# The sum of bias and key mask in the heads: from GpSimd to VectorE, one head ahead

## The chip, the cores and the metric

The kernel runs on one core of a Trainium2 chip. Its engines work side by side, each through its own list of instructions: TensorE (matrix products, PE in the profile, with its weight loads as PEld), VectorE (DVE), ScalarE (ACT), GpSimd (POOL) and SyncE (SP, which only issues DMAs here). They wait for each other by semaphores. The metric is the time of one execution in device microseconds (us), as a median of several runs.

## What is computed

A gated cross-attention layer and a feed-forward layer behind it, for two sequences. The change touches the attention alone:

```python
q = (layernorm(x) @ Wq).reshape(b, lq, h, dh)      # b = 2, lq = 512, h = 32, dh = 128
k = (ctx @ Wk).reshape(b, lk, h, dh)               # lk = 1024
v = (ctx @ Wv).reshape(b, lk, h, dh)
score = einsum('bqhd,bkhd->bhqk', q, k) / sqrt(dh) + position_bias
score = where(mask, score, -inf)
probs = softmax(score)
y = einsum('bhqk,bkhd->bqhd', probs, v).reshape(b, lq, h * dh) @ Wo
x = x + tanh(g_xattn) * y
```

With these inputs few keys are unmasked, and the kernel finds at run time a window of 160 keys for each sequence that holds them all. Of its three ways (`tight`, `paired`, `general`) the trace shows the tight one, `attend_tight`, and only this is changed.

## The kernel before

**Number format.** Matrix products run on split numbers: each operand is a high part (ScalarE's `copy` to a rounded format) and a low part (VectorE's `less`: source minus high part), and a product is three passes. So each tile that goes to TensorE has one step of ScalarE and then one of VectorE ("split").

**A head.** A head has eight tiles of 128 queries (four for each sequence, `T` = 8) by 160 keys (`KW`). `run_tight` writes the 32 heads out one behind the other on each engine. TensorE's order in head g is: scores of tiles 0 to 7, with V's projection between them; K's projection of head g + 1; the turning of V and of the probabilities (`turn_v`, `turn_p`); the first half of Q's projection for g + 1; the product of probabilities and V (`pv`); the second half of Q's projection. The scores of tile t wait from t = 4 on until VectorE has taken those of tile t - 4 out of their bank (`score_sb`).

**VectorE in a head.** For each tile `add_low` (line 1563) adds the low part of the scores to `bias_n`, and `score` (line 1557) adds the high part, negates and finds the maximum. ScalarE's exponential follows. `share_p` divides by the sums (lines 1569 to 1576). Behind that come the splits of K, V, the turned probabilities, `wv`, the first half of Q (`kq(g + 1, 1)`), the head's output (`out_n`) and the weights `wk` and `wq` of head g + 2. The second half of Q (`kq(g, 2)`) is split between the first two `add_low` of the next head.

**Bias and mask.** `bias_n` holds one head's bias, a tile of 128 by 160 for each t. SyncE loads tile t of head g + 1 as soon as `score(g, t)` is done. `hide_n` (bf16) holds a large negative number where a key is masked. GpSimd adds the two (line 1078), and counts `bias_masked`, for which `add_low` waits.

**GpSimd.** Its order in head g is: the eight adds of bias and mask of head g, and, for odd g from 3 on, `sum_left((g - 3) // 2)`, five adds of 384 columns (lines 1095 to 1099) over the outputs of heads g - 3 and g - 2. These sums need only the output of head g - 2 (`oT_hi`) and the room in `left_sum`; SyncE stores them at the end of the even head behind. The sixteenth sum stands behind the last head.

**The lead-in.** Ahead of head 0's scores x's second half is turned by TensorE in eight groups (`lead_group(14)` to `lead_group(21)`), each copied by ScalarE and split by VectorE; the scores of tiles 2 and 3 wait for the last of these splits.

Of the kernel before, what the change touches and what calls it, by code (L numbers as in the profile page):

```python
# [32 lines left out]
ALU = mybir.AluOpType  # L33
# [12 lines left out]
DMA = 16  # L46
# [9 lines left out]
def program(nc, x, ctx_in, bias, mask, g_xattn, g_ffn, Wq, Wk, Wv, Wo, ffn_Wq, ffn_Wr, ffn_keys, ffn_values,  # L56
# [6 lines left out]
    QT = S // P  # L63
# [6 lines left out]
    T = B * QT  # L70
# [60 lines left out]
    def part(where, kb, of):  # L131

        assert int((kb + of) * KB) <= where[1]
        return where[0] + int(kb * KB), int(of * KB)
# [45 lines left out]
    hide_n = at("hide_n", part(HIDE, 4, 3), [P, T, KW], BF16)  # L180
    kT_n = at("kT_n", part(KQ_K, 0, 3), [P, 2, TC], F32R)
    v_n = at("v_n", part(VV, 0, 4), [P, 2, VT_TILES, DH], F32R)
    bias_n = at("bias_n", (VV[0] + 4 * KB, 5 * KB), [P, T, KW])
# [35 lines left out]
    first, end, reach, quarters = (found[:, 3 * B * NG + 4 * B + n * B:3 * B * NG + 4 * B + (n + 1) * B] for n in range(4))  # L219
# [51 lines left out]
    with ExitStack() as stack:  # L271
# [114 lines left out]
        def sem(name):  # L386
            return stack.enter_context(nc.semaphore(name))
# [5 lines left out]
        bias_in = [sem(f"bias_in{i}") for i in range(T)]  # L393
        bias_masked = sem("bias_masked")
# [15 lines left out]
        hide_done = sem("hide_done")  # L410
# [127 lines left out]
        for n in range(2):  # L538
            order.append(("wvu", [(wvu_in[:, c, :], P) for c in range(4 * n, 4 * n + 4)],
                          lambda p, n=n: wvuT[:, p, n * BANK:(n + 1) * BANK], VB, True))  # L540
# [16 lines left out]
        for n in range(2):  # L557
            order_n.append(("wvu_twice", [(wvu_twice[:, c, :, :].rearrange("p k v -> p (k v)"), P) for c in range(4 * n, 4 * n + 4)],
                            lambda p, n=n: wvuT_n[:, p, n * BANK:(n + 1) * BANK], P, True))
# [485 lines left out]
        def _(pool):  # L1045
# [21 lines left out]
            def attend_tight():  # L1067
                def weight_n(m, h):
                    pool.wait_ge(weight_hi[m], h + 1)
                    into = split_into(m, h)  # L1070
                    nc.gpsimd.tensor_tensor(into[:, LO, :], raw_n[m], into[:, HI, :].bitcast(F32), ALU.subtract).then_inc(weight_lo[m], 1)

                def head(g, first, last):
                    for n in range(T):
                        if first:
                            pool.wait_ge(hide_done, 1)
                        pool.wait_ge(bias_in[n], DMA * (g + 1))
                        nc.gpsimd.tensor_tensor(bias_n[:, n, :], bias_n[:, n, :], hide_n[:, n, :],  # L1078
                                                ALU.add).then_inc(bias_masked, 1)
                    if first:  # L1080
                        weight_n("k", 1)
                        weight_n("q", 1)
                    if g % 2 and g >= 3:
                        sum_left((g - 3) // 2)

                def sum_left(pair):

                    even, odd, into = oT_f[2 * pair % 3], oT_f[(2 * pair + 1) % 3], left_sum[pair == PAIRS - 1]
                    pool.wait_ge(oT_hi, 4 * pair + 4)
                    if pair == PAIRS - 1:  # L1090
                        pool.wait_ge(p_turned, TT * H)
                    elif pair:
                        pool.wait_ge(left_sum_out, DMA * pair)
                    top, low = slice(0, BLOCK), slice(BLOCK, 2 * BLOCK)
                    nc.gpsimd.tensor_tensor(into[:, 0, :], even[:, top], odd[:, low], ALU.add)
                    nc.gpsimd.tensor_tensor(into[:, 1, :], even[:, top], odd[:, top], ALU.add)
                    nc.gpsimd.tensor_tensor(into[:, 2, :], odd[:, top], odd[:, low], ALU.subtract)
                    nc.gpsimd.tensor_tensor(into[:, 3, :], even[:, low], even[:, top], ALU.subtract)
                    nc.gpsimd.tensor_tensor(into[:, 4, :], even[:, low], odd[:, low], ALU.add).then_inc(left_summed, 1)

                weight_n("v", 0)
                run_tight(head)
                sum_left(PAIRS - 1)

                def late(n, ins):

                    ins.then_inc(late_gate, 1)
                    pool.wait_ge(late_gate, n)

                s = lambda i: token[:, i, LATE]  # L1110
                pool.wait_ge(late_ready, 1)
                pool.wait_ge(act_step, n_mark["sig1"])
                late(1, nc.gpsimd.tensor_scalar(s(V1), s(SIG), 1.25, 1.25, ALU.mult, ALU.add))  # L1113
                late(2, nc.gpsimd.tensor_tensor(s(U), s(NORM), s(V1), ALU.add))
                late(3, nc.gpsimd.tensor_scalar(s(U), s(U), 0.0, 5.0, ALU.max, ALU.min))
                late(4, nc.gpsimd.tensor_scalar(s(U), s(U), -TAU_LOW, 1.0 / (TAU_HIGH - TAU_LOW), ALU.add, ALU.mult))
                late(5, nc.gpsimd.tensor_scalar(s(U), s(U), 0.0, 1.0, ALU.max, ALU.min))
                late(6, nc.gpsimd.tensor_scalar(s(V2), s(U), scal[:, W1:W1 + 1], scal[:, GBIAS:GBIAS + 1], ALU.mult, ALU.add))
                pool.wait_ge(act_step, n_mark["gate1"])
                late(7, nc.gpsimd.tensor_scalar(s(V3), s(GATE), 0.5, 0.5, ALU.mult, ALU.add))  # L1120
                late(8, nc.gpsimd.tensor_scalar(s(V1), s(V3), EARLY_EXIT, None, ALU.is_ge))
                late(9, nc.gpsimd.tensor_tensor(s(V1), s(V1), s(V3), ALU.mult))
                pool.wait_ge(late_ready, 2)
                late(10, nc.gpsimd.tensor_tensor(s(V1), s(V1), s(R0), ALU.mult))
                late(11, nc.gpsimd.tensor_scalar(s(COEF), s(V1), scal[:, TG_F:TG_F + 1], None, ALU.mult))
# [44 lines left out]
        def _(dve):  # L1170
            V = nc.vector
# [63 lines left out]
            def lead_group(k):  # L1235
                dve.wait_ge(start_hi, k + 1)
                dst = start_dst_n(k)
                less(dst[:, LO], start_src_n(k), dst[:, HI]).then_inc(start_lo, 1)
# [300 lines left out]
            def attend_tight():  # L1539
                count[0], norms[0] = INIT_STEPS, STATS_STEPS + RSTD_STEPS  # L1540

                def kq(g, part_, nth=None):
                    dve.wait_ge(kq_hi, 3 * g + (part_ if nth is None else nth) + 1)
                    if part_ == 0:
                        ins = less(kT_n[:, LO, :], proj_ps[0][:, 0:TC], kT_n[:, HI, :])
                    else:
                        cols = slice((part_ - 1) * S, part_ * S)
                        ins = less(qT_p[:, LO, cols], proj_ps[part_ % 2][:, :], qT_p[:, HI, cols], SCALE)
                    ins.then_inc(kq_lo, 1)

                def score(g, t):
                    if t == 0:
# [4 lines left out]
                    V.tensor_tensor_reduce(probs_tile(t), SCORE_BANKS[t % 4][:, 0:KW], bias_n[:, t, :], -1.0, NO_SCORE,  # L1557
                                           ALU.add, ALU.min, negmax_p[:, t:t + 1]).then_inc(score_sb, 1)

                def add_low(g, t):  # L1560
                    dve.wait_ge(score_done, T * g + t + 1)
                    dve.wait_ge(bias_masked, T * g + t + 1)
                    V.tensor_tensor(bias_n[:, t, :], SCORE_BANKS[t % 4][:, KW:2 * KW], bias_n[:, t, :], ALU.add).then_inc(low_added, 1)  # L1563
# [30 lines left out]
                def out_n(g):  # L1594
                    dve.wait_ge(oT_hi, 2 * g + 2)
                    less(oT_n[:, LO, :], PV_BANKS[1][:, HALF:], oT_n[:, HI, :]).then_inc(oT_lo, 1)

                def weight_n(m, h):
                    if h < H:
                        dve.wait_ge(weight_hi[m], h + 1)  # L1600
                        into = split_into(m, h)
                        less(into[:, LO, :], raw_n[m], into[:, HI, :]).then_inc(weight_lo[m], 1)

                def head(g, first, last):
                    add_low(g, QT if first else 0)
                    for t in range(QT if first else 0, T):
                        if t + 1 < T:
                            if t == 0:
                                kq(g, 2)
                            add_low(g, t + 1)  # L1610
                        score(g, t)
                        if t == 5:
                            share_p(g, 0)
                    share_p(g, 1)

                    if not last:
                        kq(g + 1, 0)
                    v_all(g)
                    for n in range(TT):
                        pT_tile(g, n)  # L1620
                    weight_n("v", g + 1)
                    if last:
                        cut_low(1)
                    if not last:
                        kq(g + 1, 1)
                    out_n(g)
                    weight_n("k", g + 2)
                    weight_n("q", g + 2)
                    if g == H - 2:
                        cut_step(0)  # L1630
                        cut_sums(1)
# [16 lines left out]
                kq(0, 0, 1)  # L1648
                for k in range(14, 22):
                    lead_group(k)  # L1650
                add_low(0, 0)
                for t in range(QT):
                    if t + 1 < QT:
# [2008 lines left out]
```

## Time and profile before

| | us |
|---|---|
| Median of 3 runs | 1222.13 (1220.4 to 1222.62) |
| The profiled execution | 1218.35 |
| Its span, first to last instruction | 1216.5 |
| TensorE busy in it | 1171.3 (96%) |
| VectorE busy | 883.1 (73%) |
| ScalarE busy | 638.4 (52%) |
| GpSimd busy | 244.6 (20%) |

The heads run from about 50 to 800 us, and the rest are the output projection and the feed-forward layer. TensorE is busy nearly all the time, so what counts for the other engines is whether TensorE waits for them at some place, and not their busy time. In a timeline row the first number is the start, the second the duration, and a bracket tells how long the engine had been idle and which work it had waited for. A duration reaches from issue to end, so that adjacent instructions of one engine overlap a little.

### The profile page before, as it was taken

The page shows a single profiled execution, that of the slowest core. Times are in us where ns is not written, and L with a number is a line of the kernel's source. Part 1 is how long each engine was busy: PE and PEld are TensorE (multiplying, and loading weights), DVE is VectorE, ACT ScalarE, POOL GpSimd, SP SyncE. Part 2 cuts the span into 40 slices and gives each one's busy share as a digit, 9 for nine tenths or more (in the row PEclk, how much of TensorE's full clock was granted, in tenths as well). Part 3 has the DMA queues.
Part 4 walks back from the last instruction along what each step waited for, and adds up shares of the span by engine and source line. Part 5 has one row for each costly group of instructions (what it writes and reads, how often), then busy time and mean ns, then how long its engine had stood idle before and what let it go on. Part 6 is the DMA issues. An engine that isn't in the chain of part 4 may idle for free.

```text
span 1216.5 us, 19688 instructions
## 1 busy us (share of the span) xinstructions
PE 1171.3 (96%) x6319; PEld 1019.8 (84%) x6319; DVE 883.1 (73%) x2005; ACT 638.4 (52%) x1370; POOL 244.6 (20%) x360
## 2 busy tenths in 40 slices
PE   3999999999999999999999999989999999899986
PEld 3888998898899889889988988968888888778865
DVE  6776776777677777767767776786887988836366
ACT  5655565555555555555555555564453544535553
POOL 1413243143133232331431331320000000000000
PEclk9999999999999999999999999999999999999999
DMA  8345544553553454445435535599867866745513
GB/s 271 100 124 152 140 128 114 164 144 90 157 167 98 139 154 123 127 141 147 133 107 163 149 93 154 192 305 345 297 217 263 282 235 196 250 157 180 184 61 141
DMA packets 194867, 206.36 MB, mean 170 GB/s; under 512 B 15490, under 2 KB 161924, under 8 KB 194628
## 3 DMA queue, kind: packets, MB, share of 16 engines
q1 hardware_dynamic: 194756, 205.03, 54.0%
q8 instruction: 52, 0.85, 0.3%
q14 instruction: 59, 0.48, 0.1%
HBM read 170.38 MB, written 34.60 MB: 168 GB/s over the span
## 4 chain that ended last, share of the span: by engine, by line
PE 88%; DVE 7%; ACT 2%; issue 1%; DMA 1%; SPq 0%; DVEq 0%; ACTq 0%
PE proj_ps L2437 29%; PE turn_ps L2071 10%; PE proj_ps L2071 8%; PE turn_ps L2578 5%; PE score_ps L2578 4%; PE proj_ps L2578 3%; PE score_ps L2057 3%; PE turn_ps L2057 2%; PE out_ps L2484 2%; PE score_ps L2638 2%; PE head_ps L2578 2%; PE out_ps L2578 2%; PE head_ps L2484 2%; PE score_ps L2458 2%; PE proj_ps L2596 2%; PE head_ps L2596 2%
## 5 line engine op out<-in xcount | busy, mean ns | idle before, releaser
L1078 POOL TENSOR_TENSOR bias_n<-bias_n,hide_n 128x160 f32<-128x160 f32 x256 | 137.0, 558 | 509.8 <-DMA bias_n<-in_fside_Bx32xSxS_dram 504.5
L2437 PE MATMUL proj_ps<-xnT_p,wq 128*128 128x512 f32 x768 | 181.5, 392 | 1.5 <-DVE xnT_p L1198 1.5
L2437 PE MATMUL proj_ps<-xnT_p,wq_odd 128*128 128x512 f32 x768 | 181.2, 391 | 0.0
L2437 PEld LDWEIGHTS proj_ps<-xnT_p,wq 128*128 128x128 f32 x768 | 142.9, 188 | 30.8 <-DVE xnT_p L1198 1.7
L3230 ACT ACTIVATE probs_n<-probs_n,row 128x160 f32<-128x160 f32 x256 | 109.4, 427 | 111.3 <-DVE row L1557 108.3
L2437 PEld LDWEIGHTS proj_ps<-xnT_p,wq_odd 128*128 128x128 f32 x768 | 143.0, 188 | 29.2
L2071 PE MATMUL turn_ps<-ctxT_n,wv 128*128 128x320 f32 x768 | 163.8, 322 | 0.0
L2939 ACT ACTIVATE qT_p<-proj_ps 128x512 fp32r<-128x512 f32 x64 | 38.2, 598 | 186.9 <-PE proj_ps L2437 186.9
L2071 PE MATMUL proj_ps<-ctxT_n,wk 128*128 128x320 f32 x768 | 118.0, 309 | 0.0
L2071 PEld LDWEIGHTS turn_ps<-ctxT_n,wv 128*128 128x128 f32 x768 | 114.3, 189 | 0.0
L2071 PEld LDWEIGHTS proj_ps<-ctxT_n,wk 128*128 128x128 f32 x768 | 113.9, 188 | 0.3 <-DVE ctxT_n L1198 0.3
L2939 ACT ACTIVATE left<-left_in 128x768 fp32r<-128x768 f32 (+1 forms) x64 | 48.8, 763 | 81.4 <-PE turn_ps L2578 28.4
L1563 DVE TENSOR_TENSOR bias_n<-score_ps,bias_n 128x160 f32<-128x160 f32 x128 | 41.1, 322 | 58.9 <-PE score_ps L2459 50.4
L1199 DVE SCALAR_TENSOR_TENSOR qT_p<-proj_ps,qT_p 128x512 fp32r<-128x512 f32 x64 | 44.3, 692 | 54.4 <-ACT qT_p L2939 51.7
L2939 ACT ACTIVATE right<-right_in 128x512 fp32r<-128x512 f32 x112 | 66.2, 624 | 27.5 <-DVE right_in L1678 25.0
L1113 POOL TENSOR_SCALAR token<-token 128x2 f32<-128x2 f32 x1 | 0.2, 191 | 393.9 <-ACT token L3393 393.9
L1198 DVE TENSOR_TENSOR wo_n<-wo_in,wo_n 128x1024 fp32r<-128x1024 f32 x32 | 39.0, 1221 | 55.1 <-ACT wo_n L2939 55.1
L2578 PE MATMUL score_ps<-right,left 128*128 128x512 f32 x288 | 73.4, 391 | 1.9 <-DVE right L1198 1.9
L1198 DVE TENSOR_TENSOR left<-left_in,left 128x768 fp32r<-128x768 f32 (+1 forms) x64 | 55.4, 866 | 27.1 <-ACT left L2939 27.1
L2578 PE MATMUL turn_ps<-right,left 128*128 128x512 f32 x288 | 74.2, 395 | 0.6 <-DVE right L1198 0.6
L1198 DVE TENSOR_TENSOR right<-right_in,right 128x1024 fp32r<-128x1024 f32 (+1 forms) x64 | 70.5, 1101 | 2.4 <-ACT right L2939 0.4
L1198 DVE TENSOR_TENSOR pT_n<-turn_ps,pT_n 64x512 fp32r<-64x512 f32 (+1 forms) x96 | 65.9, 686 | 1.5
(344 smaller groups left out, 2372.2 us busy)
## 6 DMA issues: line engine op xcount, KB each, us to landing
right_in<-in_L_xattn_Wo_dram SPq DMA_DIRECT2D x48, 512.0 KB, 4.8
bias_n<-in_fside_Bx32xSxS_dram SPq DMA_DIRECT2D x256, 80.0 KB, 2.2
left_in<-left_dram SPq DMA_DIRECT2D x48, 384.0 KB, 3.8
raw<-in_L_xattn_Wq_dram SPq DMA_DIRECT2D x32, 512.0 KB, 5.8
raw<-in_L_xattn_Wk_dram SPq DMA_DIRECT2D x32, 512.0 KB, 4.8
raw_v<-in_L_xattn_Wv_dram SPq DMA_DIRECT2D x32, 512.0 KB, 4.2
wo_in<-in_L_xattn_Wo_dram SPq DMA_DIRECT2D x32, 512.0 KB, 3.5
left_dram<-left_sum SPq DMA_DIRECT2D x16, 960.0 KB, 4.7
```

Source lines behind the costliest of these rows:

```text
L1078: nc.gpsimd.tensor_tensor(bias_n[:, n, :], bias_n[:, n, :], hide_n[:, n, :], ALU.add).then_inc(bias_masked, 1)
L1198: return V.tensor_tensor(dst, src, hi.bitcast(F32), ALU.subtract)
L1199: return V.scalar_tensor_tensor(out=dst, in0=src, scalar=scale, in1=hi.bitcast(F32), op0=ALU.mult, op1=ALU.subtract)
L1563: V.tensor_tensor(bias_n[:, t, :], SCORE_BANKS[t % 4][:, KW:2 * KW], bias_n[:, t, :], ALU.add).then_inc(low_added, 1)
L2057: last = pe.transpose(dst[:, n * P:n * P + rows], blk, ident[0:rows, 0:rows])
L2071: return pe.matmul(dst[:, 0:cols.stop - cols.start], w[m][:, a, c * DH:(c + 1) * DH], src[:, b, c, cols], start=(n == 0), stop=(n == 3 * N ...
L2437: return pe.matmul(dst[:, 0:cols.stop - cols.start], weights[:, a, c * DH:(c + 1) * DH], src[:, b, c, cols], start=(n == 0), stop=(n == 3 ...
L2484: mm = pe.matmul(PV_BANKS[n // 2][:, :], v_n[:, a, 3 * (n // 2), :], pT_n[:, n, h, :], start=(n == 0 and (a, h) == PASSES[0]), stop=(n == ...
L2578: mm = pe.matmul(TURNS_OF[c], left[at_][:, a, a_at, i * P:(i + 1) * P], right[at_][:, b, b_at, :], start=(pair == 0 and k == 0), stop=(pai ...
L2596: mm = pe.matmul(ACC[j], oT_in[k % 4][:, a, t * P:(t + 1) * P], wo[k % 3][:, b, n * BANK:(n + 1) * BANK], start=(k == 0 and i == 0), stop= ...
L2939: return A.activation(dst, src, ACT.Copy, scale=scale)
L3230: A.activation(probs_tile(t), probs_tile(t), ACT.Exp, bias=negmax_p[:, t:t + 1], scale=-1.0, accum_out=rowsum_p[:, t:t + 1]).then_inc(exp_ ...
```

## The change

The eight adds of bias and mask leave GpSimd's head and are issued by VectorE as `mask_bias(g, t)`, with the same operands and semaphores. For head 0 one stands behind each of the eight splits of the lead-in. For head g + 1 they are issued in head g: tiles 0 to 3 behind the split of Q's first half and ahead of `out_n`, tiles 4 to 7 behind the splits of wk and wq, ahead of the next head's first `add_low`.

```diff
@@ GpSimd, attend_tight @@
                 def head(g, first, last):
-                    for n in range(T):
-                        if first:
-                            pool.wait_ge(hide_done, 1)
-                        pool.wait_ge(bias_in[n], DMA * (g + 1))
-                        nc.gpsimd.tensor_tensor(bias_n[:, n, :], bias_n[:, n, :], hide_n[:, n, :],
-                                                ALU.add).then_inc(bias_masked, 1)
                     if first:
                         weight_n("k", 1)
                         weight_n("q", 1)
@@ VectorE, attend_tight @@
+                def mask_bias(g, t):
+                    if g == 0:
+                        dve.wait_ge(hide_done, 1)
+                    dve.wait_ge(bias_in[t], DMA * (g + 1))
+                    V.tensor_tensor(bias_n[:, t, :], bias_n[:, t, :], hide_n[:, t, :], ALU.add).then_inc(bias_masked, 1)
+
...
                     if not last:
                         kq(g + 1, 1)
+                        for t in range(QT):
+                            mask_bias(g + 1, t)
                     out_n(g)
                     weight_n("k", g + 2)
                     weight_n("q", g + 2)
+                    if not last:
+                        for t in range(QT, T):
+                            mask_bias(g + 1, t)
...
                 for k in range(14, 22):
                     lead_group(k)
+                    mask_bias(0, k - 14)
```

The order on VectorE at a head boundary, from the split of Q's first half to that of its second half in the next head, before (`L1199` is Q's split, `L1563` the low add):

```order
L1199 SCALAR_TENSOR_TENSOR qT_p<-proj_ps,qT_p 128x512 [waits kq_hi]
L1198 TENSOR_TENSOR oT_n<-out_ps,oT_n 128x256 [waits oT_hi]
L1198 TENSOR_TENSOR wk<-raw,wk 128x1024 [waits weight_hi_k]
L1198 TENSOR_TENSOR wq<-raw,wq 128x1024 [waits weight_hi_q]
L1563 TENSOR_TENSOR bias_n<-score_ps,bias_n 128x160 [waits bias_masked,score_done]
L1199 SCALAR_TENSOR_TENSOR qT_p<-proj_ps,qT_p 128x512 [waits kq_hi]
```

Nothing stands between Q's split and `out_n`, nor between wq and the low add. The same place now, up to the low add, which follows the last row:

```order
L1193 SCALAR_TENSOR_TENSOR qT_p<-proj_ps,qT_p 128x512 [waits kq_hi]
L1558 TENSOR_TENSOR bias_n<-bias_n,hide_n 128x160 [waits bias_in0]
L1558 TENSOR_TENSOR bias_n<-bias_n,hide_n 128x160 [waits bias_in1]
L1558 TENSOR_TENSOR bias_n<-bias_n,hide_n 128x160 [waits bias_in2]
L1558 TENSOR_TENSOR bias_n<-bias_n,hide_n 128x160 [waits bias_in3]
L1192 TENSOR_TENSOR oT_n<-out_ps,oT_n 128x256 [waits oT_hi]
L1192 TENSOR_TENSOR wk<-raw,wk 128x1024 [waits weight_hi_k]
L1192 TENSOR_TENSOR wq<-raw,wq 128x1024 [waits weight_hi_q]
L1558 TENSOR_TENSOR bias_n<-bias_n,hide_n 128x160 [waits bias_in4]
L1558 TENSOR_TENSOR bias_n<-bias_n,hide_n 128x160 [waits bias_in5]
L1558 TENSOR_TENSOR bias_n<-bias_n,hide_n 128x160 [waits bias_in6]
L1558 TENSOR_TENSOR bias_n<-bias_n,hide_n 128x160 [waits bias_in7]
```

Eight adds have come in, four at each of two places; the steps around them keep their order, and only their line numbers move.

The order on GpSimd from the first sum (heads 0 and 1) to the third, before:

```order
L1078 TENSOR_TENSOR bias_n<-bias_n,hide_n 128x160 x24
L1095 TENSOR_TENSOR left_sum_100<-oT_f_96,oT_f_97 128x384
L1096 TENSOR_TENSOR left_sum_100<-oT_f_96,oT_f_97 128x384
L1097 TENSOR_TENSOR left_sum_100<-oT_f_97 128x384
L1098 TENSOR_TENSOR left_sum_100<-oT_f_96 128x384
L1099 TENSOR_TENSOR left_sum_100<-oT_f_96,oT_f_97 128x384
L1078 TENSOR_TENSOR bias_n<-bias_n,hide_n 128x160 x16
L1095 TENSOR_TENSOR left_sum_100<-oT_f_98,oT_f_96 128x384
```

The sums stand behind 24 mask adds (heads 1 to 3) and then behind 16 each. The same place now:

```order
L1089 TENSOR_TENSOR left_sum_100<-oT_f_96,oT_f_97 128x384 [waits oT_hi]
L1090 TENSOR_TENSOR left_sum_100<-oT_f_96,oT_f_97 128x384
L1091 TENSOR_TENSOR left_sum_100<-oT_f_97 128x384
L1092 TENSOR_TENSOR left_sum_100<-oT_f_96 128x384
L1093 TENSOR_TENSOR left_sum_100<-oT_f_96,oT_f_97 128x384
L1089 TENSOR_TENSOR left_sum_100<-oT_f_98,oT_f_96 128x384 [waits left_sum_out,oT_hi]
```

The sums are all that GpSimd has left in the heads, each waiting directly for the output of its two heads.

## Rows read from the trace of the kernel before

**Rows 1.** Stretches: PE, PEld, DVE, ACT, POOL busy (instructions), PEclk, DMA share, GB/s.
```profile
60.00:790.00 730.00, 729.53 (x4187) 657.53 (x4186) 531.97 (x1417) 402.39 (x984) 216.41 (x317) 1.00 0.48 137
```

**Rows 2.** TensorE's weight loads' waits, 60 to 790 us: total, times, longest.
```profile
PEld turn_ps L2057 <- DVE probs_n L1576: 1.7, 7, 0.4
PEld score_ps L2057 <- ACT vT L2939: 1.1, 4, 0.4
```

**Rows 3.** Chain that ended last, K's projection: start us, us, what.
```profile
80.00 3.52 PE proj_ps L2071 x24
...
743.57 3.52 PE proj_ps L2071 x24
...
767.17 3.52 PE proj_ps L2071 x24
```

**Rows 4.** Timeline, head boundary: start us, us, engine, line, operation [idle before].
```profile
282.97 0.42 DVE L1198 TENSOR_TENSOR oT_n<-out_ps,oT_n 128x256 fp32r<-128x256 f32 x1 [1.18 <-ACT oT_n L2939]
...
283.92 1.23 DVE L1198 TENSOR_TENSOR wk<-raw,wk 128x1024 fp32r<-128x1024 f32 x1 [0.52 <-ACT wk L2939]
285.06 1.22 DVE L1198 TENSOR_TENSOR wq_odd<-raw,wq_odd 128x1024 fp32r<-128x1024 f32 x1
...
287.94 0.32 DVE L1563 TENSOR_TENSOR bias_n<-score_ps,bias_n 128x160 f32<-128x160 f32 x1 [1.66 <-PE score_ps L2459]
...
288.35 0.69 DVE L1199 SCALAR_TENSOR_TENSOR qT_p<-proj_ps,qT_p 128x512 fp32r<-128x512 f32 x1
...
288.96 0.31 DVE L1563 TENSOR_TENSOR bias_n<-score_ps,bias_n 128x160 f32<-128x160 f32 x1
...
289.19 0.32 DVE L1557 CUSTOM_DVE_ANT_0 probs_n<-score_ps,bias_n 128x160 f32<-128x160 f32 x1
289.43 0.08 DVE L1557 DVE_READ_ACCUMULATOR2_ANT row<- 128x1 f32 x1
...
290.32 0.31 PE L2458 MATMUL score_ps<-kT_n,qT_p 128*128 128x320 f32 x1
```

**Rows 5.** Timeline 15 us later: GpSimd's first sum add.
```profile
298.27 1.02 POOL L1095 TENSOR_TENSOR left_sum<-oT_f,oT_f 128x384 f32<-128x384 f32 x1
```

**Rows 6.** Timeline, sixteenth sum: VectorE and GpSimd together, then VectorE alone.
```profile
803.36 1.47 POOL L1097 TENSOR_TENSOR left_sum<-oT_f 128x384 f32<-128x384 f32 x1
...
805.30 1.77 DVE L1198 TENSOR_TENSOR left<-left_in,left 128x768 fp32r<-128x768 f32 x1
807.00 2.03 DVE L1198 TENSOR_TENSOR right<-right_in,right 128x1024 fp32r<-128x1024 f32 x1
...
810.15 0.95 DVE L1198 TENSOR_TENSOR left<-left_in,left 128x768 fp32r<-128x768 f32 x1
811.02 1.21 DVE L1198 TENSOR_TENSOR right<-right_in,right 128x1024 fp32r<-128x1024 f32 x1
```

**Rows 7.** Timeline, lead-in: VectorE's splits, TensorE behind them.
```profile
40.59 0.69 DVE L1198 TENSOR_TENSOR xnT_p<-proj_ps,xnT_p 128x512 fp32r<-128x512 f32 x1
...
42.76 0.69 DVE L1198 TENSOR_TENSOR xnT_p<-out_ps,xnT_p 128x512 fp32r<-128x512 f32 x1 [0.19 <-ACT xnT_p L2939]
...
46.00 0.68 DVE L1198 TENSOR_TENSOR xnT_p<-out_ps,xnT_p 128x512 fp32r<-128x512 f32 x1
...
46.74 0.41 PE L2458 MATMUL turn_ps<-kT_n,qT_p 128*128 128x320 f32 x1 [1.09 <-DVE xnT_p L1198]
```

**Rows 8.** Timeline: the normalising step with and without GpSimd masking.
```profile
293.15 2.56 POOL L1078 TENSOR_TENSOR bias_n<-bias_n,hide_n 128x160 f32<-128x160 f32 x4 [0.29 <-DMA bias_n<-in_fside_Bx32xSxS_dram]
293.48 0.98 DVE L1576 TENSOR_TENSOR probs_n<-probs_n,row 128x512 f32<-128x512 f32 x1
...
296.70 0.68 DVE L1576 TENSOR_TENSOR probs_n<-probs_n,row 128x512 f32<-128x512 f32 x1
```

**Rows 9.** Stretches, one with idle TensorE.
```profile
1036.00:1040.00 4.00, 2.86 (x12) 2.17 (x12) 3.77 (x10) 3.27 (x6) 0.00 (x0) 1.00 0.57 190
```

**Rows 10.** Timeline ahead of the last head's scores, VectorE.
```profile
784.01 1.28 DVE L1678 TENSOR_TENSOR right_in<-right_in 128x512 f32<-128x512 f32 x2
```

## The prediction

> **What bounds the kernel now.** I read the stretch table first, then the waits, the chain, and last the timeline of one head boundary. From 60 to 790 us, where the heads run, TensorE is busy 729.53 of 730.00 us [rows 1]. VectorE is busy 531.97 us there and GpSimd 216.41 us, so both have idle time, and neither is the bound on average. What little TensorE waits for in the heads comes at one place, the turning of V and of the probabilities behind K's projection: 1.7 us for VectorE's normalised probabilities, 1.1 us for ScalarE's copy of V [rows 2]. The chain gives the same from outside: K's projection starts at 80.00 us and, 29 heads later, at 767.17 us [rows 3], which is 23.70 us a head. An undisturbed head takes 23.60 (from 743.57 to 767.17 [rows 3]), so all waiting of these 29 heads together is 687.17 - 29 x 23.60 = 2.8 us. The change can give back no more than that, whatever it frees; it can lose much more, since each stall of TensorE inside a head is paid in full.
>
> **The head boundary.** [Rows 4] is one, a boundary behind an odd head. VectorE is idle for 1.18 us until ScalarE has copied the head output, starts `oT_n` on it at 282.97, then splits wk and wq (1.23 and 1.22 us), then is idle for 1.66 us until the first scores. TensorE starts the scores of tile 4 at 290.32, and these need VectorE to be done with tile 0, which it is at 289.51 (289.43 + 0.08). So VectorE is 0.8 us ahead of what TensorE asks for.
>
> **Part 1: eight more adds on VectorE.** No row shows this add on VectorE. Its operands lie in SBUF. Rows with two SBUF inputs give 0.95 us for 768 columns and 1.21 for 1024 [rows 6], so 1.02 ns a column; 160 columns are 0.95 - 608 x 0.00102 = 0.33 us long. The nearest row of the same size, a score add with one input in PSUM, steps to the next instruction in 0.23 us (288.96 to 289.19 [rows 4]). I take 0.24 us each. Four take 0.96 us of the 1.18 us ahead of `oT_n`, and four take 0.96 us of the 1.66 us ahead of the scores. Both sets fit, with 0.2 and 0.7 us to spare, and cost nothing as long as GpSimd is quiet. The bias has been there long before: it is loaded during the head's own scores, behind which it is not read until the next boundary.
>
> **Part 2: GpSimd's adds go.** VectorE's normalising step over 512 columns takes 0.98 us at 293.48, with GpSimd masking from 293.15 on, and 0.68 us at 296.70, without [rows 8]. That 0.30 us is what makes VectorE late for TensorE at the turning. With no masking on GpSimd this goes, and with it nearly all of the 2.8 us: -2.8.
>
> **Part 3: what moves on GpSimd.** This is the term that decides. The five adds of `sum_left` stand behind the eight mask adds in GpSimd's order and start at 298.27 [rows 5], because the masks wait for their bias. What they really need, the output of the odd head, was there by 282.97. Once the masks are gone, they start at about 282.98, 15 us earlier, right under VectorE's wk, wq and the four new adds. This happens behind odd heads alone: 15 times (the sixteenth sum already starts at once today).
>
> What such an overlap costs is in the trace, at that sixteenth sum. A GpSimd add there lasts 1.47 us where the plain one at 298.27 lasts 1.02 [rows 5], and VectorE's adjacent steps 1.77 and 2.03 us [rows 6]. The same two VectorE steps a few us later, with GpSimd done, last 0.95 and 1.21 [rows 6]. So each step of VectorE with both inputs in SBUF lets one GpSimd add go first, and that costs it 0.82 us (1.77 - 0.95, 2.03 - 1.21). Laid out on [rows 4]: the first sum add runs from 282.98 to 284.0 beside `oT_n`, which reads PSUM, and wk (283.92) gets in about as it ends. Then they take turns: second add, wq, third, mask 4, fourth, mask 5, fifth, masks 6 and 7. That is four waits of 0.82, or 3.28 us.
>
> VectorE's four masks would end their turn at 285.06 + 1.14 + 0.96 = 287.16 (1.14 is wk's start to wq's); with the waits it is 290.44. From there to the end of score tile 0 it needs 0.24 (low add), 0.61 (Q's low part, 288.35 to 288.96), 0.23 and 0.32, that is 1.40 us, and TensorE starts 0.06 us behind a release (VectorE ends at 46.68, TensorE starts at 46.74 [rows 7]). So tile 4's scores start at 291.90 rather than 290.32: a stall of about 1.57 us. Afterwards VectorE needs 0.47 us a tile (0.24 + 0.23) and TensorE more, with a piece of V's projection between two tiles, so VectorE catches up and there is no second stall, but TensorE has no idle time to get the 1.57 back. 15 x 1.57 = +23.6. In general the stall for n waits is 0.82n - 1.71: nothing for two, 0.75 for three, 1.57 for four, 2.4 for five. Bounds: 0 and 2.4 us a boundary, so 0 to +36.
>
> The Trainium skill (SBUF — State Buffer, Who interferes with whom) says that a VectorE instruction with two SBUF inputs and a GpSimd instruction that reads SBUF block each other in turn of issue, for the whole instruction. The trace agrees in kind and shows 0.82 us where the whole sum add is 1.02 us; by the whole 1.02 the stall would be 2.4 us.
>
> **Part 4: the lead-in.** Eight adds go between the eight splits of x's second half. TensorE waits 1.09 us for the last split, at 46.74 [rows 7], so delays there are paid. The first split starts at 40.59 and the last at 46.00, seven steps in 5.41 us, some of them with VectorE idle (0.19 us ahead of 42.76 [rows 7]). A 512-wide step takes 0.61 us when nothing is waited for (as in [rows 4]), and 0.85 with an add: the last split then starts at 40.59 + 7 x 0.85 = 46.54. +0.5, between 0.2 (idle time absorbs more) and 1.9 (seven adds of 0.24 and their waits hide nowhere).
>
> **Part 5: the last boundary.** Ahead of head 31 VectorE has extra steps until 785.29 [rows 10] and no gap, so the four adds make it 0.96 us later; the 0.8 us it is ahead covers most. +0.1.
>
> **The sum.** The profiled execution took 1218.35 us: its span 1216.5 and 1.85 around it. 1218.35 - 2.8 + 23.6 + 0.5 + 0.1 = 1239.75, or +21.4. On the median of 1222.13, which lies 3.8 above the profiled execution, that is 1243.5 us.
>
> **Rivals.** First, the gaps hold and there is no quarrel: VectorE's back-to-back steps keep GpSimd out, or let it in twice at most. Then only -2.8 + 0.6 is left, 1219.9 us. For it speaks that the sums can wait (today they start 15 us later without harm) and nothing obliges them to win; against it speak the turns taken in [rows 6], where no VectorE step got ahead twice. It is the outcome of the advice in the Trainium skill (GPSIMD Engine Reference, Engine selection) to put elementwise adds on VectorE. Chance 0.13.
>
> Second, the masks are so short that the next one asks before GpSimd is back, so that only three waits fall in: 15 x 0.75 - 2.2 = +9.1, 1231 us. Chance 0.13.
>
> Third, the stalls bring TensorE's clock down. Its granted clock is 1.00 in the heads [rows 1]. From 1036 to 1040 us TensorE was busy for 2.86 of 4.00 us and kept 1.00 [rows 9], so I give 0.04 to it; half clock for some 3 us behind each stall would add 15 x 1.5, giving about 1266 us.
>
> Fourth, five waits in place of four (the first sum also catches wk): 15 x 2.4 - 2.2 = +33.8, 1256 us. Chance 0.05. My forecast has the remaining 0.65.
>
> **The numbers.** A measurement of this kernel tells some 0.2%, 2.4 us, from no change. The no-quarrel case lies just at that edge and splits between faster (0.07) and same (0.06); all others are slower, 0.87. The range reaches from the three-wait case to a stall of 2.0 us: 1229 to 1250.
>
> **What would show it.** In the changed kernel's trace: the first sum add right behind the odd head's `oT_n`; wq and some masks there at 2.0 and 1.1 us instead of 1.22 and 0.33; TensorE idle some 1.5 us, put down to VectorE's score step, ahead of tile 4, in heads 2, 4, ..., 30 and in no odd one; K-projection starts 25.2 and 23.6 us apart by turns; the normalising step at 0.68 throughout. If sums and masks overlap at their plain lengths, the forecast is wrong and the first rival holds.

## The result and the profile after

| | before | after |
|---|---|---|
| Median, runs side by side on one chip | 1221.27 us (1220.17 to 1222.62, 4 runs) | 1242.56 us (1241.73 to 1243.4, 4 runs) |
| Ratio after / before, 95% interval | | 1.0181 [1.0163, 1.0199] |
| Profiled execution | 1218.35 us | 1242.81 us |
| Its span | 1216.5 us | 1241.0 us |

The change makes the kernel 21.3 us slower. First the page's busy times and GpSimd's slices of the span:

```profile
PE 1174.2 (95%) x6319; PEld 1021.7 (82%) x6319; DVE 970.6 (78%) x2261; ACT 635.9 (51%) x1370; POOL 127.8 (10%) x104
...
POOL 1202202202012022021020120220000000000000
```

GpSimd's work has halved (244.6 to 127.8 us), and VectorE has 87 us more. TensorE does the same work in both (1171.3 and 1174.2 us), so most of the 24.5 us that the span grew is time in which it waits. Busy times of VectorE and GpSimd include waiting for each other: in sums_late below, the same instructions take 928.8 and 95.4 us. The stretch table of the heads, with the columns of [rows 1], and then the waits of TensorE and of its weight loads (total, times, longest), which answer to [rows 2]:

```profile
60.00:815.00 755.00, 732.52 (x4199) 659.62 (x4198) 617.82 (x1672) 401.83 (x993) 105.95 (x75) 1.00 0.46 133
```

```profile
PE score_ps L2464 <- DVE row L1551: 22.1, 15, 1.5
PE score_ps L2063 <- ACT vT L2945: 0.4, 1, 0.4
...
PEld score_ps L2464 <- DVE qT_p L1193: 25.6, 15, 1.7
PEld score_ps L2063 <- ACT vT L2945: 0.7, 1, 0.7
```

TensorE is busy 732.52 of 755.00 us, at a granted clock of 1.00. What is missing is one wait, 15 times over: the scores of a tile (L2464) for VectorE's score step (L1551). The waits for the normalised probabilities in [rows 2] are gone. The timeline of one such boundary, VectorE first; it answers to [rows 4]:

```profile
290.41 0.42 DVE L1192 TENSOR_TENSOR oT_n<-out_ps,oT_n 128x256 fp32r<-128x256 f32 x1 [0.24 <-ACT oT_n L2945]
291.36 1.22 DVE L1192 TENSOR_TENSOR wk<-raw,wk 128x1024 fp32r<-128x1024 f32 x1 [0.52 <-ACT wk L2945]
292.50 2.03 DVE L1192 TENSOR_TENSOR wq_odd<-raw,wq_odd 128x1024 fp32r<-128x1024 f32 x1
294.46 3.48 DVE L1558 TENSOR_TENSOR bias_n<-bias_n,hide_n 128x160 f32<-128x160 f32 x4
297.87 0.31 DVE L1563 TENSOR_TENSOR bias_n<-score_ps,bias_n 128x160 f32<-128x160 f32 x1
...
299.17 0.07 DVE L1551 DVE_READ_ACCUMULATOR2_ANT row<- 128x1 f32 x1
```

GpSimd at the same place, which answers to [rows 5]:

```profile
290.46 1.02 POOL L1089 TENSOR_TENSOR left_sum<-oT_f,oT_f 128x384 f32<-128x384 f32 x1 [41.84 <-ACT oT_n L2945]
291.43 2.03 POOL L1090 TENSOR_TENSOR left_sum<-oT_f,oT_f 128x384 f32<-128x384 f32 x1
293.42 1.99 POOL L1091 TENSOR_TENSOR left_sum<-oT_f 128x384 f32<-128x384 f32 x1
295.37 1.09 POOL L1092 TENSOR_TENSOR left_sum<-oT_f 128x384 f32<-128x384 f32 x1
296.43 1.09 POOL L1093 TENSOR_TENSOR left_sum<-oT_f,oT_f 128x384 f32<-128x384 f32 x1
```

And TensorE:

```profile
297.06 0.31 PE L2464 MATMUL head_ps<-kT_n,qT_p 128*128 128x320 f32 x1
...
299.39 0.39 PE L2464 MATMUL score_ps<-kT_n,qT_p 128*128 128x320 f32 x1 [1.47 <-DVE row L1551]
```

The first sum add starts 0.05 us behind `oT_n`. Then the engines take turns: second sum add, wq (2.03 in place of 1.22), third, mask 4, fourth, mask 5, fifth, mask 6. Four masks take 3.48 us together, where four in the gap ahead of `oT_n` take 1.02. That is four waits. VectorE is done with tile 0 at 299.24, and TensorE has been idle for 1.47 us when it starts at 299.39. The head loses more than that, 1.70 us (below), since adjacent durations overlap: at the pace of the kernel before, this product would have started at 297.76, 1.63 us earlier, and it takes 0.39 us instead of 0.31. wk keeps its 1.22, since no second sum add was asking yet when it came.

The starts of K's projection, which answer to [rows 3], here from the timeline:

```profile
276.96 3.68 PE L2077 MATMUL proj_ps<-ctxT_n,wk 128*128 128x320 f32 x24
...
302.25 3.68 PE L2077 MATMUL proj_ps<-ctxT_n,wk 128*128 128x320 f32 x24
325.85 3.68 PE L2077 MATMUL proj_ps<-ctxT_n,wk 128*128 128x320 f32 x24
```

25.29 us across a boundary behind an odd head and 23.60 across the next, and so through all heads but the first, whose 24.3 us are the same in all ten kernels of this study. **Where the 24.5 us of the span are**, by these starts: 1.1 ahead of the first K projection (35.46 against 34.36 us), 0.4 from there to the second one (21.57 against 21.14), 22.7 over the 30 head periods to the last one, 0.23 behind it. The first 1.1 us lie ahead of every changed instruction. They are this one execution's: in the ten profiled executions of this study that start is anywhere between 34.3 and 36.7 us, whichever kernel it is.

### The profile page after: what moved, and what is told of

The parts are those of the page before. It is cut to its first block and busy times, and to the rows that moved or that the text cites. A ratio compares the mean times of both kernels' runs of the same rounds, so it can differ in the third digit from the quotient of the medians.

```text
span 1241.0 us, 19688 instructions
## 1 busy us (share of the span) xinstructions
PE 1174.2 (95%) x6319; PEld 1021.7 (82%) x6319; DVE 970.6 (78%) x2261; ACT 635.9 (51%) x1370; POOL 127.8 (10%) x104
## 5 line engine op out<-in xcount | busy, mean ns | idle before, releaser
L1558 DVE TENSOR_TENSOR bias_n<-bias_n,hide_n 128x160 f32<-128x160 f32 x256 | 104.7, 468 | 0.0
L1089 POOL TENSOR_TENSOR left_sum<-oT_f,oT_f 128x384 f32<-128x384 f32 x16 | 16.3, 1021 | 662.4 <-ACT oT_n L2945 662.4
L2945 ACT ACTIVATE wo_n<-wo_in 128x1024 fp32r<-128x1024 f32 x32 | 33.8, 1058 | 61.0 <-PE turn_ps L2602 55.7
```

The lines of the kernel that those rows point to most:

```text
L1558: V.tensor_tensor(bias_n[:, t, :], bias_n[:, t, :], hide_n[:, t, :], ALU.add).then_inc(bias_masked, 1)
L2945: return A.activation(dst, src, ACT.Copy, scale=scale)
```

## The experiments

Three theories stood against each other. A: the sums start too early, each VectorE step with two SBUF inputs lets one sum add pass, and four such waits at 15 boundaries are the loss. B: the eight adds are themselves too much for VectorE's gaps. C: something else does it, such as TensorE's clock, or the early sums by themselves, whatever VectorE has at the boundary (this is what the expectation of sums_first_on_gpsimd calls C). Each measured time below stands beside runs of the kernel before on the same chip.

### sums_late: the change, with the sums held back

```diff
                     if g % 2 and g >= 3:
+                        pool.wait_ge(norm_done, B * g)
                         sum_left((g - 3) // 2)
```

> The changed kernel with one wait more: GpSimd's sums for the output projection start only when VectorE has normalised the probabilities of the head that runs, some 15 us later than in the changed kernel and where they were before. Theory A (each of VectorE's steps with two SBUF inputs lets one sum add go first, four times at 15 head boundaries): TensorE's 15 stalls of 1.5 us ahead of tile 4 vanish, the mask adds all last 0.32 us and wq 1.22, every head takes 23.60 us; 1242.6 - 25.5 = 1217.1, up to 1219 us. Theory B (the eight adds themselves make VectorE late at the boundary): it stays within 3 us of 1242.6.

Measured: 1217.36 us against 1220.72, ratio 0.9976 [0.9964, 0.9988]. VectorE's masks behind wq and the low add, then GpSimd's first sum add, in the timeline:

```profile
286.01 1.02 DVE L1559 TENSOR_TENSOR bias_n<-bias_n,hide_n 128x160 f32<-128x160 f32 x4
287.76 0.32 DVE L1564 TENSOR_TENSOR bias_n<-score_ps,bias_n 128x160 f32<-128x160 f32 x1 [0.72 <-PE score_ps L2466]
...
296.88 1.00 POOL L1090 TENSOR_TENSOR left_sum<-oT_f,oT_f 128x384 f32<-128x384 f32 x1 [42.01 <-DVE probs_n L1577]
```

The four masks take 1.02 us and 0.72 us of the gap is left. All head periods behind the first are 23.60 us (the first is 24.34, as before the change), and from 60 to 790 us TensorE waits for VectorE nowhere. One wait on GpSimd gives back 25 us and turns the loss into a gain, so B falls: the adds fit, and the whole loss is where the sums start.

### sums_first_on_gpsimd: the kernel before, with the sums ahead of the masks

```diff
                 def head(g, first, last):
+                    if g % 2 and g >= 3:
+                        sum_left((g - 3) // 2)
                     for n in range(T):
...
-                    if g % 2 and g >= 3:
-                        sum_left((g - 3) // 2)
```

> The kernel before, with the masks still on GpSimd, but the sums written ahead of the masks in GpSimd's head, so that they start as early as in the changed kernel. Theory A: only wq has a sum add to wait for at the boundary, one wait of 0.82 us in a gap of 1.66, so TensorE doesn't stall ahead of tile 4; the contention between masks and the normalising step stays; 1221.3 us, within 2. Theory C (the early sums do the harm by themselves, whatever VectorE has there): 15 stalls as in the changed kernel, some 1240 us.

Measured: 1220.61 us, ratio 1.0005 [0.9992, 1.0017], no difference. GpSimd's first sum add and VectorE there:

```profile
282.66 1.02 POOL L1095 TENSOR_TENSOR left_sum<-oT_f,oT_f 128x384 f32<-128x384 f32 x1 [7.60 <-ACT oT_n L2939]
...
284.70 2.04 DVE L1198 TENSOR_TENSOR wq_odd<-raw,wq_odd 128x1024 fp32r<-128x1024 f32 x1
287.58 0.33 DVE L1563 TENSOR_TENSOR bias_n<-score_ps,bias_n 128x160 f32<-128x160 f32 x1 [0.84 <-PE score_ps L2459]
```

The early start alone costs one turn (wq at 2.04), which the gap covers: 1.66 us of idle time in [rows 4] are 0.84 here. The loss needs both halves of the change, the sums that come early and the four short steps that give them three more turns.

### one_sum_add_late and two_sum_adds_late: the number of waits

The same wait ahead of the fifth sum add alone, and ahead of the fourth and fifth:

```diff
                     nc.gpsimd.tensor_tensor(into[:, 3, :], even[:, low], even[:, top], ALU.subtract)
+                    if pair < PAIRS - 1:
+                        pool.wait_ge(norm_done, B * (2 * pair + 3))
                     nc.gpsimd.tensor_tensor(into[:, 4, :], even[:, low], odd[:, low], ALU.add).then_inc(left_summed, 1)
```

> The changed kernel, with the fifth of the five sum adds held back until the head that runs has normalised its probabilities. Theory A: three waits are left at the boundary (wq and two masks), VectorE is 0.82 us earlier, the stall of TensorE shrinks from 1.70 to 0.88 us: 1242.6 - 15 x 0.82 = 1230.3 us. Theory B: 1242 us.

> As the last one with the fourth and fifth add held back. Theory A: two waits are left (wq and one mask), VectorE is 1.64 us earlier and the stall of 1.70 us is nearly gone, 0.06 us: 1242.6 - 15 x 1.64 = 1218.0 us, the same as with all sums late within 1.5 us, since VectorE is ahead by the rest. Theory B: 1242 us.

Measured: 1231.0 us, ratio 1.0087 [1.0064, 1.011], and 1219.23 us, ratio 0.9981 [0.997, 0.9992]. TensorE's wait with one add late:

```profile
PE score_ps L2466 <- DVE row L1553: 9.8, 15, 0.7
```

Its head periods are 24.48 and 23.60 us by turns; with two adds late, 23.67 and 23.60. Each sum add taken out of the boundary takes one wait and 0.82 us of stall with it: 1.70 for four, 0.88 for three, 0.07 for two. The slope is the one in the prediction; the constant is 1.58 where it had 1.71.

### late_and_lead: sums held back, and head 0's masks back on GpSimd

```diff
                     if first:
+                        for n in range(T):
+                            pool.wait_ge(hide_done, 1)
+                            pool.wait_ge(bias_in[n], DMA)
+                            nc.gpsimd.tensor_tensor(bias_n[:, n, :], bias_n[:, n, :], hide_n[:, n, :],
+                                                    ALU.add).then_inc(bias_masked, 1)
...
                     if g % 2 and g >= 3:
+                        pool.wait_ge(norm_done, B * g)
                         sum_left((g - 3) // 2)
...
                     lead_group(k)
-                    mask_bias(0, k - 14)
```

> The changed kernel with the sums held back as before, and head 0's eight mask adds back on GpSimd, so that the lead-in is as in the kernel before. Theory A: TensorE's wait for the last split of the lead-in goes back from 1.53 to 1.1 us: 0.4 us less than with the sums late alone, 1217.0 us or 0.9973 of before. Rival: the adds on GpSimd end later than on VectorE and the first low add waits for them: same as with the sums late alone.

Measured: 1217.91 us against 1221.66, ratio 0.9968 [0.9955, 0.9981]. This is the best ratio of all, 3.8 us faster than before, but its interval overlaps that of sums_late, so the times don't tell the two apart. The traces do. TensorE behind the last split of the lead-in, in the kernel after (it answers to [rows 7]):

```profile
48.26 0.41 PE L2464 MATMUL turn_ps<-kT_n,qT_p 128*128 128x320 f32 x1 [1.52 <-DVE xnT_p L1192]
```

And in this one:

```profile
48.51 0.42 PE L2469 MATMUL turn_ps<-kT_n,qT_p 128*128 128x320 f32 x1 [1.09 <-DVE xnT_p L1198]
```

Its wait is the 1.09 us of [rows 7] again. From the first K projection to the second it takes 21.14 us, as before does and as sums_first_on_gpsimd does within 0.01; the seven kernels with the eight adds in the lead-in take 21.57 to 22.12.

### eight_early: all eight masks ahead of the head's output

```diff
-                        for t in range(QT):
+                        for t in range(T):
                             mask_bias(g + 1, t)
                     out_n(g)
                     weight_n("k", g + 2)
                     weight_n("q", g + 2)
-                    if not last:
-                        for t in range(QT, T):
-                            mask_bias(g + 1, t)
```

> The changed kernel, with the sums as early as there, but all eight mask adds ahead of the head output's low part, none behind wq. Eight adds take 1.9 us in a gap of 1.18, so the low part and with it wk come up to 0.75 us later. Theory A: only wk or wq is left to wait for sum adds, two waits at most in front of the first scores, and VectorE is free 1.4 us or less behind its old time, inside the gap of 1.66: no stall ahead of tile 4, 1218 us. Theory B (eight adds are too much work at the boundary): stays above 1235.

Measured: 1224.59 us, ratio 1.0029 [1.0018, 1.004]: slower, where I had expected a gain. VectorE in the timeline, and three of GpSimd's sum adds, the first, third and fifth:

```profile
282.90 3.62 DVE L1558 TENSOR_TENSOR bias_n<-bias_n,hide_n 128x160 f32<-128x160 f32 x8
286.43 0.41 DVE L1192 TENSOR_TENSOR oT_n<-out_ps,oT_n 128x256 fp32r<-128x256 f32 x1
286.77 1.70 DVE L1192 TENSOR_TENSOR wk<-raw,wk 128x1024 fp32r<-128x1024 f32 x1
288.39 2.03 DVE L1192 TENSOR_TENSOR wq_odd<-raw,wq_odd 128x1024 fp32r<-128x1024 f32 x1
...
284.21 1.06 POOL L1089 TENSOR_TENSOR left_sum<-oT_f,oT_f 128x384 f32<-128x384 f32 x1 [40.54 <-ACT oT_n L2942]
...
286.29 1.09 POOL L1091 TENSOR_TENSOR left_sum<-oT_f 128x384 f32<-128x384 f32 x1
...
289.30 2.00 POOL L1093 TENSOR_TENSOR left_sum<-oT_f,oT_f 128x384 f32<-128x384 f32 x1
```

I had counted on two turns, at wk and wq. But eight adds need 2.0 us and the sums start 1.3 us behind their first, so that the last of the masks get two turns of their own: 3.62 us for eight, 1.6 more than plain. Four of the five sum adds hold VectorE up (two masks, wk and wq), and the fifth waits itself behind wq and holds up nobody. `oT_n` comes 2.2 us behind the moment at which its input was there (284.21, when GpSimd starts on it), wk takes 0.48 us too much and wq 0.81. The head periods are 24.03 and 23.60, a stall of 0.43, and 15 of them are 6.5 us. What matters is which steps stand on VectorE between the sums' start and their end, wherever they were meant to be.

### sums_halved and sums_doubled: the size and the number of the turns

For sums_halved, ten adds of 192 columns do the work of five of 384:

```diff
-                    nc.gpsimd.tensor_tensor(into[:, 0, :], even[:, top], odd[:, low], ALU.add)
...
+                    halves = ((0, 192), (192, 384)) if pair < PAIRS - 1 else ((0, 384),)
+                    for lo, hi in halves:
+                        t_, l_ = slice(lo, hi), slice(BLOCK + lo, BLOCK + hi)
+                        nc.gpsimd.tensor_tensor(into[:, 0, lo:hi], even[:, t_], odd[:, l_], ALU.add)
...
```

For sums_doubled the five adds of 384 columns are computed twice, the second time over the first:

```diff
+                    nc.gpsimd.tensor_tensor(into[:, 0, :], even[:, top], odd[:, low], ALU.add)
...
+                    nc.gpsimd.tensor_tensor(into[:, 4, :], even[:, low], odd[:, low], ALU.add).then_inc(summed_once, 1)
+                    pool.wait_ge(summed_once, pair + 1)
                     nc.gpsimd.tensor_tensor(into[:, 0, :], even[:, top], odd[:, low], ALU.add)
...
```

> The changed kernel with each of the first fifteen sums done in ten adds of 192 columns rather than five of 384, nothing else moved. Theory A, a turn is one GpSimd instruction and costs VectorE the time that it holds the operands: five turns (wq and four masks) of about 0.4 us, half of 0.82, give 2.0 us rather than 3.28, so the stall shrinks from 1.70 to 0.4 us: 1242.6 - 15 x 1.3 = 1223 us; the mask adds last 0.7 us. If a turn has a fixed price whatever its length: five turns of 0.82, 1255 us.

> The changed kernel with each sum computed twice over (ten adds of 384 columns, the second five behind the first). Theory A: five waits fall in at the boundary rather than four, since VectorE has five more such steps behind the first sum add (wq and four masks): stall 1.70 + 0.82 = 2.52 us, 1242.6 + 15 x 0.82 = 1255 us; the adds that are left then meet the normalising step of the head, which may add up to 0.8 us a boundary: up to 1267. If the cost went with GpSimd's total work (double): 15 x 1.70 more, 1268 us and nine waits.

Measured for sums_halved: 1225.4 us, ratio 1.0032 [1.002, 1.0044]. GpSimd's first add of the boundary and VectorE's steps beside the others:

```profile
285.30 0.61 POOL L1092 TENSOR_TENSOR left_sum<-oT_f,oT_f 128x192 f32<-128x192 f32 x1 [39.85 <-ACT oT_n L2949]
...
286.20 1.34 DVE L1196 TENSOR_TENSOR wk<-raw,wk 128x1024 fp32r<-128x1024 f32 x1 [0.52 <-ACT wk L2949]
287.46 1.62 DVE L1196 TENSOR_TENSOR wq_odd<-raw,wq_odd 128x1024 fp32r<-128x1024 f32 x1
289.00 2.64 DVE L1562 TENSOR_TENSOR bias_n<-bias_n,hide_n 128x160 f32<-128x160 f32 x4
```

wq and all four masks now have a turn each, and a turn costs 0.40 us (1.62 - 1.22, and (2.64 - 1.02) / 4) instead of 0.82, for an add of 0.61 us instead of 1.02. With wk's 0.12 that is 2.14 us of waiting. Less the same 1.58 it makes 0.56, and the head period is 24.17, 0.57 above 23.60. So a turn is one GpSimd instruction, its price goes with that instruction's length, and the number of turns is set by VectorE's steps as much as by GpSimd's.

Measured for sums_doubled: 1281.85 us, ratio 1.0495 [1.048, 1.051], 15 us above the top of what I had expected. TensorE's wait, VectorE's wq and masks at one boundary, and then the stretches around that stall, with the columns of [rows 1]:

```profile
PE score_ps L2471 <- DVE row L1558: 34.6, 15, 2.3
```

```profile
299.44 2.04 DVE L1199 TENSOR_TENSOR wq_odd<-raw,wq_odd 128x1024 fp32r<-128x1024 f32 x1
301.40 4.31 DVE L1565 TENSOR_TENSOR bias_n<-bias_n,hide_n 128x160 f32<-128x160 f32 x4
```

```profile
295.00:304.80 9.80, 9.80 (x52) 8.38 (x50) 8.55 (x12) 4.20 (x7) 7.32 (x6) 1.00 0.64 191
304.80:307.20 2.40, 0.09 (x2) 0.06 (x1) 2.40 (x8) 0.15 (x1) 2.40 (x3) 1.00 0.23 69
307.20:310.20 3.00, 3.00 (x12) 3.00 (x13) 1.87 (x12) 2.27 (x10) 2.26 (x3) 0.50 0.39 91
```

The count of waits holds: five in place of four, wq and all four masks (4.31 - 1.02 = 4 x 0.82), since one sum add more stands opposite the last mask. The first boundary's period is 26.12 us, a stall worth 2.52, which continues 0.07, 0.88, 1.70. At the other 14 boundaries the period is about 27.7: TensorE is idle for 2.31 us, and then its granted clock is 0.50, the lower of its two levels (1.2 GHz), for 3.4 us. That adds some 1.5 us each, 21 in all, and is what I had left out. The remaining 6 us or so lie behind the heads: from the last K projection to the end it takes 456.5 us in place of 449.8. The sixteenth sum is doubled too, and TensorE has two waits there that the kernel after doesn't show, 1.18 and 1.74 us, with 3.4 us at clock 0.50 behind the second. So the clock, named under C, takes its part here and not in the kernel after, whose stalls leave TensorE idle for 1.47 us with the clock at 1.00 behind them. I didn't test lengths between the two.

## Why the prediction was right, and where it was not

**The direction and the mechanism** (Part 3) held. The first sum add stands right behind `oT_n`, the order of the turns is the one laid out, mask steps 4, 5 and 6 and wq pay 0.82 us each, and even the low add comes where it was put: 7.46 us behind `oT_n`'s start, against 290.44 - 282.97 = 7.47 in the working. sums_late shows that this is the whole loss, and the two kernels with late adds show the slope.

**The size of a stall** was short: 1.57 predicted, 1.70 measured, which over 15 is 2.0 us. Two small terms failed. TensorE starts 0.15 us behind VectorE's release (299.24 to 299.39), where I took 0.06 from the lead-in. And the first score product behind a stall takes 0.39 us where its neighbours take 0.31, 0.08 more that the release doesn't show. From `oT_n`'s start to the end of tile 0 VectorE takes 8.83 us where the working has 8.87, so that 0.09 + 0.08 - 0.04 makes the 0.13; no run measured any of these alone.

**Part 1** held: four mask adds take 1.02 us together, and where GpSimd is quiet both sets fit (sums_late keeps 0.24 us ahead of `oT_n` and 0.72 ahead of the low add; the working had 0.2 and 0.7). **Part 2** held: over the 30 head periods 15 x 1.70 - 22.7 = 2.8 us have come back, and the normalising step is at 0.684 us in its 61 instances. **Part 4** was +0.5 and is +0.4, with the wait up from 1.09 to 1.52. **Part 5** was +0.1 and is nothing: TensorE waits for the scores at no sixteenth place, and from the start of the last K projection to the first product of the output projection it is 23.60 us in both traces. The 0.23 us come later, where nothing was changed.

**The total.** The working gave +21.4 us; the traces, without the 1.1 us ahead of the change, show +23.4. The medians differ by 21.3. That the forecast of 1243.5 lies within 1 us of 1242.56 is therefore partly luck. I put 3.8 us on top of the profiled execution, as the median of before lay above it. The profile of the kernel after lies only 0.25 from its median. Why the kernel before usually takes longer than in its profiled execution stays open. sums_late and late_and_lead gain about 1 us more on the medians than their traces give up to the last K projection (3.4 for 2.2 us and 3.8 for 2.8). That would fit if the kernel before usually lost more to the contention of Part 2 than it did in the profiled execution, but no second trace of it shows that.

**The rivals.** No quarrel (0.13): refuted by the trace; VectorE's steps in SBUF let GpSimd in each time. Its saving of 2.2 us is near what comes out once the sums are held back (3.4 and 3.8 us against before), so the advice of the Trainium skill (GPSIMD Engine Reference, Engine selection) to give such adds to VectorE does pay here, by some 0.3%, once what remains on GpSimd is kept off the boundary. Three waits and five waits: neither came in the kernel after (four, 15 times), but three give the time of one_sum_add_late (1231.0, as the rival had it), and five the first boundary of sums_doubled, before the clock falls. The clock: not in the kernel after, but with its predicted price of some 1.5 us a stall it came in sums_doubled. By the Trainium skill (SBUF — State Buffer, Who interferes with whom) what the two engines share is an exclusive lock: the one that issues first has it for its whole instruction, and the other is blocked. The traces agree in kind; as the price they show 0.82 us for an add of 1.02 and 0.40 for one of 0.61. By the whole 1.02 the stall would be the 2.4 us of the working, where 1.70 was measured.

## What to carry over

When work leaves an engine, look at what is left on it: its remaining instructions move up to whatever they really wait for, and here that was the one place where the other engine had just been filled. Count the turns: here each VectorE step with two SBUF inputs that met a GpSimd add paid once, by that add's length and not its own, so four short steps in a gap are up to four turns. And if a step may be late, say so with a wait; a single one on GpSimd was worth 25 us, more than the change itself moved.

## What the runs showed of the hardware that was not expected

- In the boundaries shown, VectorE and GpSimd alternate over SBUF, and both wait: GpSimd's second and third sum adds last 2.03 and 1.99 us, the one behind wk and the other behind wq, and VectorE's wq 2.03 behind the second, where alone they take 1.02 and 1.22. `oT_n`, whose step has an input in PSUM, is not held up: in eight_early it starts while the third sum add runs (286.43 in 286.29 to 287.38) and takes 0.41 us, against 0.42 in [rows 4].
- At both lengths measured, the price of a turn is the GpSimd add's length less 0.2 us: 0.82 for 1.02, 0.40 for 0.61.
- An idle time of 2.31 us of TensorE, in otherwise busy surroundings, was followed by 3.4 us at clock 0.50 in 14 of 15 cases; 1.47 us, 15 times, never was. The length of the waits doesn't decide alone: as the heads end, waits of 1.4, 1.2 and 0.5 us stand within 5 us in both before and after, and only in before was the clock at 0.50 behind them, for 3.4 us.
- The start of a program scatters: the first K projection began between 34.3 and 36.7 us in ten profiles, as much as several of the effects studied here. The distance from one K projection to the next repeats within 0.03 us in the kernels whose masks run on VectorE (0.1 in sums_doubled, where the clock falls), and is the better measure of a change inside the heads. With the masks on GpSimd it scatters between 23.59 and 24.05 us.
